# Routing and expert kernel: slot and weight instructions spread over two steps, and ScalarE's first copies moved ahead

## The chip, the cores and the metric

One NeuronCore of a Trainium2 chip. The metric is the device time of one execution in microseconds; the kernel before has a median of 2190.77 us over 3 runs.

## The reference

Two transformer layers on 8192 tokens (16 batches of 512) of 128 numbers, float32. The change lies in the second layer:

```
x = layernorm(x + attention1(x))          # causal, 16 heads, width 8 each for the values
dist = sqrt(max(|x - centroid|^2, 1e-12))  # 8 experts
w, sel = top_k(dist, 2); w = softmax(w)
out = sum over the two chosen e of  w * ((silu(x Wg[e] + bg[e]) * (x W1[e] + b1[e])) W2[e] + b2[e])
x = layernorm(x + out)
```

## The kernel before

The program runs in four stages with a barrier between them: `layer0`, `attention1`, `experts1`, `combine1`. Every engine has its own queue, written out by hand and worked through in order; engines wait for one another on semaphores (`when` is a wait that is left out for a count of zero).

`attention1` goes through 256 steps, one for each batch b (16) and head h (16). In a step, PE multiplies scores of the four blocks of queries (`scores`, 128x512 first, so its start marks the step's), DVE masks them and takes the maximum (`mask_and_max`), ACT takes the exponential (`exponentials`), PE transposes the probabilities (`turn`, into `ps_t`), ACT copies the transposed tile as float16 (`copy_lead`, `leadT`) and DVE keeps what that left out (`take_rest`, `restT`), and PE multiplies both with the values (`weighted_values`). The values are split into three parts by POOL (`split_values`, a head ahead). `take_rest(.., 0)` of a step is the first thing that DVE does in the step after, and PE's `turn` may not overwrite a `ps_t` before DVE has read it.

The tokens of a finished batch, called a group g, are routed to experts while later batches compute. `steps` calls `route(g, h)` on each engine at the end of step h of batch g + 1, and with h + 16 in batch g + 2. The routing of a group is a chain over all engines:

- h = 2 to 8: the projection, the layer norm (`inverse` on POOL, `norm3` on ACT into `rows0`).
- h = 9 to 11: squared distances, tops and their indices on DVE; `make_rows` (rows of the second choice and the tokens' numbers) and `distances` (the root, by a power) on POOL; `pick` on DVE.
- h = 12: PE counts the picks (`count`, into `ps_r`), ACT takes the exponential `r_wexp`.
- h = 13: POOL makes `r_wden`; DVE makes the places in the experts' lists (`find_places`: `place`, `base`, `masked`, `slot`, `slot_idx`) and the first weight (`first_weights`, a reciprocal into `rows0`).
- h = 14: POOL makes the second weight (`second_weights`) and begins to scatter rows to the experts' lists in DRAM (`scatter`, an indirect DMA of 128 rows), two in each of four steps, 14 to 17; group 14 sends four at a time.

The routing of group 15, and the end of that of group 14, runs alone after the last step; then DVE makes the tables `tile_expert` and `tile_row`.

`experts1` goes through 136 tiles of 128 rows. SP loads a tile's rows (`row_in`), PE transposes them, ACT copies the transpose (`copy_xT`), PE multiplies with the gate and the up weights, ACT applies silu, DVE multiplies both (`e_hid`), PE multiplies down, DVE adds and POOL scatters the result. The weights of a tile's expert are copied into a buffer, half by DVE, half by ACT (`copy_up`, two tiles ahead), from a place that is read from `tile_expert`. The table that silu needs is loaded by an instruction of ACT's queue of its own, which stands ahead of the first function that is not in the table in use.

Of the kernel before, what the change touches and what calls it, by code (L numbers as in the profile page):

```python
# [18 lines left out]
ACT = mybir.ActivationFunctionType  # L19
# [776 lines left out]
def attention1(nc, sh, wp, wpT, bp, bv1, cT, keep, routing, expert_loads):  # L796
# [11 lines left out]
    S, B, NG = sh.seq, sh.blocks, sh.batches  # L808
# [7 lines left out]
    with ExitStack() as ctx:  # L816
# [130 lines left out]
        with nc.Block() as block:  # L947
# [24 lines left out]
            def _(pool):  # L972
# [95 lines left out]
                def scatter(g, places):  # L1068
                    pool.wait_ge(slots_ready, g + 1)
                    wait_alone(pool, rows_ready, 3 * (g + 1), pool_passed)  # L1070
                    wait_alone(pool, weight_ready, 2 * (g + 1), pool_passed)
                    for n in places:
                        r, i = n // B, n % B
                        pool.indirect_dma_start(  # L1074
                            out=rows_dram[:, :], out_offset=bass.IndirectOffsetOnAxis(ap=slot_idx[:, n:n + 1], axis=0),
                            in_=blk(rows[r], i, ROW), in_offset=None).then_inc(scattered, 16)
# [8 lines left out]
                def route(g, h):  # L1085
                    if h == 2:
                        bias_x2T(g)
                    if h == 5:
                        inverse(g, 0)
                    if h == 8:  # L1090
                        inverse(g, 1)
                    if h == 10:
                        make_rows(g)
                    if h == 11:
                        distances(g)
                    if h == 13:
                        denominators(g)
                    if h == 14:
                        second_weights(g)
                    at_once = 4 if g == NG - 2 else 2  # L1100
                    if 14 <= h < 14 + 2 * B // at_once:
                        scatter(g, range(at_once * (h - 14), at_once * (h - 13)))

                def route_alone(g, h):
                    if g == NG - 1 or (g == NG - 2 and h >= H):
# [243 lines left out]
            def _(dve):  # L1349
# [132 lines left out]
                def pick(g):  # L1482

                    dve.wait_ge(pick_step, PICK * g + 2 + 2 * B)
                    dve.tensor_copy(top_idxf[:, :], top_idx[:, :]).then_inc(pick_step, 1)
                    dve.wait_ge(pick_step, PICK * g + 3 + 2 * B)
                    when(dve, place_step, PLACE * g)
                    dve.sem_inc(passed_dve, 1)
                    by_rank = [P, 2, B, E]
                    dve.tensor_tensor(picked[:, :].rearrange("p (r i e) -> p r i e", r=2, e=E),  # L1490
                                      iota[:, :].rearrange("p (r i e) -> p r i e", r=2, e=E),
                                      by_tile(top_idxf, 8)[:, :, 0:2].rearrange("p i r -> p r i").unsqueeze(3)
                                      .to_broadcast(by_rank), ALU.is_equal).then_inc(pick_step, 1)
                    dve.wait_ge(pick_step, PICK * (g + 1))
                    when(dve, place_ps, g)
                    dve.sem_inc(passed_dve, 1)
                    dve.tensor_tensor(picked16[:, E:(B + 1) * E], blk(picked, 0, B * E), blk(picked, 1, B * E), ALU.add)\
                       .then_inc(picked_ready, 1)

                def find_places(g):  # L1500

                    dve.wait_ge(place_ps, g + 1)
                    when(dve, place_step, PLACE * g)
                    dve.sem_inc(passed_dve, 1)
                    dve.tensor_tensor(by_tile(place, E), ps_r[:, 0:B * E].rearrange("p (i c) -> p i c", c=E),
                                      base[:, :].unsqueeze(1).to_broadcast([P, B, E]), ALU.add)\
                       .then_inc(place_step, 1)
                    dve.wait_ge(place_step, PLACE * g + 1)
                    dve.tensor_tensor(base[:, :], base[:, :], ps_r[:, B * E:(B + 1) * E], ALU.add)\
                       .then_inc(place_step, 1)  # L1510
                    dve.tensor_tensor(masked[:, :].rearrange("p (r n) -> p r n", r=2),
                                      place[:, :].unsqueeze(1).to_broadcast([P, 2, B * E]),
                                      picked[:, :].rearrange("p (r n) -> p r n", r=2), ALU.mult)\
                       .then_inc(place_step, 1)
                    dve.wait_ge(place_step, PLACE * g + 3)
                    dve.tensor_reduce(slot[:, :], by_tile(masked, E), AX_X, ALU.add).then_inc(place_step, 1)
                    dve.wait_ge(place_step, PLACE * (g + 1))
                    when(dve, scattered, 16 * 2 * B * g)
                    dve.sem_inc(passed_dve, 1)
                    dve.tensor_copy(slot_idx[:, :], slot[:, :]).then_inc(slots_ready, 1)  # L1520

                def first_weights(g):
                    dve.wait_ge(wden_ready, g + 1)
                    when(dve, scattered, 16 * 2 * B * g)
                    dve.sem_inc(passed_dve, 1)
                    dve.reciprocal(by_tile(rows[0], ROW)[:, :, P], wden[:, :]).then_inc(weight_ready, 1)

                def route(g, h):
                    if h == 4:
                        moments_of(g, 0)  # L1530
                        if g == NG - 1:
                            moments_of(g, 1)
                    if h == 5:
                        scale(g, 0)
                    if h == 7 and g < NG - 1:
                        moments_of(g, 1)
                    if h == 8:
                        scale(g, 1)
                    if h == 9:
                        square_distances(g)  # L1540
                        find_tops(g)
                    if h == 10:
                        find_indices(g)
                    if h == 11:
                        pick(g)
                    if h == 13:
                        find_places(g)
                        first_weights(g)
                steps(step, route)(dve)


# [40 lines left out]
def experts1(nc, sh, weights, ident, routing, results):  # L1592
# [8 lines left out]
    with ExitStack() as ctx:  # L1601
        def sb(name, shape, dt=F32):
            return ctx.enter_context(nc.sbuf_tensor(name, shape, dt))
# [8 lines left out]
        row_out = [sb(f"row_out{r}", [P, P]) for r in range(R)]  # L1612
        xT = [sb(f"e_xT{j}", [P, P]) for j in range(2)]
        wide = [sb(f"e_wide{w}", [P, WIDE]) for w in range(W)]
        silu = [sb(f"e_silu{j}", [CH, C * P]) for j in range(2)]
        hid = [sb(f"e_hid{j}", [CH + 1, C * P]) for j in range(2)]

# [30 lines left out]
        with nc.Block() as block:  # L1648
# [87 lines left out]
            @block.scalar  # L1736
            def _(act):
                def copy_xT(u, r):
                    n = R * u + r
                    act.wait_ge(xT_ps, n + 1)  # L1740
                    when(act, up_ps, n - 1)
                    act.activation(xT[r % 2][:, :], ps_x[:, 0:P], ACT.Copy, scale=2.0).then_inc(xT_sb, 1)

                def apply_silu(u, r):
                    n = R * u + r
                    act.wait_ge(gate_ps, n + 1)
                    when(act, hid_ready, C * (n - 1))
                    for c in range(C):
                        act.activation(silu[r % 2][:, c * P:(c + 1) * P], ps_g[r % 2][0:CH, c * P:(c + 1) * P],  # L1749
                                       ACT.Silu, bias=wide[r % W][0:CH, HID + c:HID + c + 1])\  # L1750
                           .then_inc(silu_ready, 1)

                def copy_up(u, r, e):
                    n = R * u + r
                    when(act, up_ps, n - W + 1)
                    when(act, hid_ready, C * (n - W + 1))
                    act.copy(wide[r % W][:, HALF:WIDE], wide_sb[:, bass.ds(e * WIDE + HALF, HALF)]).then_inc(up_copied, 1)

                def step(u, r, alive):
                    if alive(-1):  # L1760
                        copy_xT(*back(u, r, -1))
                    if alive(0):
                        apply_silu(u, r)
                    if alive(-2):
                        ahead = back(u, r, -2)
                        copy_up(*ahead, expert_of(mybir.EngineType.Activation, *ahead))
                copy_xT(0, 0)
                for r in range(2):
                    copy_up(0, r, expert_of(mybir.EngineType.Activation, 0, r))
                steps(step)  # L1770

            @block.vector
# [255 lines left out]
```

## Time and profile before

| | before |
|---|---|
| median of 3 runs | 2190.77 us (2188.96 to 2191.76) |
| profiled execution, its own time | 2186.65 us |
| its span, first to last instruction | 2184.9 us |
| PE, DVE, ACT, POOL busy | 93%, 81%, 72%, 49% |
| mean granted clock of PE | 0.975 |
| attention, first to last scores | 536.8 to 1802.4 us of the span |
| experts, first to last transposed rows copied | 1844.1 to 2126.9 us |

Busy shares are means over four stages that differ. The attention loop is the longest of them; what a change there is worth is read from the time that a step takes, and from what ended the waits in it.

### The profile page before, as it was taken

The numbers are of one execution on the slowest core, as the hardware profiler recorded it, in microseconds if no ns is written. First come the engines' busy times: TensorE is split into PE (matmuls) and PEld (weight loads), VectorE is DVE, ScalarE is ACT, GpSimd is POOL, SyncE is SP. The second block draws the span as 40 slices with busy tenths as digits, with TensorE's granted clock in tenths as the row PEclk, the third lists the DMA queues.
The fourth block names the chain that finished last, engine by engine and source line by source line (L and its number), as shares of the span: only waits on it lengthen the run. The fifth ranks groups of instructions, "written<-read, shape, count | busy, mean of one in ns | idle before, by whom it ended". The sixth has DMA issues, their size and how long they took to land. (4 is left out here: it accounts for less than half of the span.)

```text
span 2184.9 us, 59761 instructions
## 1 busy us (share of the span) xinstructions
PE 2037.5 (93%) x16112; PEld 1524.8 (70%) x16112; DVE 1778.6 (81%) x5918; ACT 1563.4 (72%) x3951; POOL 1060.6 (49%) x2184
## 2 busy tenths in 40 slices
PE   7999999997999999999999999999999993999990
PEld 5666666664776776676676677677677663999990
DVE  7999999992888888888888888888888884777765
ACT  3666566665888877887887887887878782777774
POOL 6777878783124344334334334434434435444445
PEclk9999999998999999999999999999999996999995
DMA  2000000000000000000000000000200001222227
GB/s 77 23 29 22 29 22 29 24 24 23 2 2 12 2 12 12 4 9 11 7 7 12 9 4 12 12 2 11 89 2 12 12 3 42 64 65 64 67 59 231
DMA packets 63632, 62.84 MB, mean 29 GB/s; under 512 B 9834, under 2 KB 58613, under 8 KB 62855
## 3 DMA queue, kind: packets, MB, share of 16 engines
q1 hardware_dynamic: 54906, 42.64, 6.5%
q0 software_dynamic: 8448, 16.93, 2.2%
q8 instruction: 121, 1.98, 0.4%
q14 instruction: 157, 1.29, 0.2%
HBM read 33.17 MB, written 22.69 MB: 26 GB/s over the span
## 5 line engine op out<-in xcount | busy, mean ns | idle before, releaser
L1368 DVE SCALAR_TENSOR_TENSOR restT<-ps_t,leadT 128x512 f16<-128x512 f32 (+1 forms) x768 | 458.9, 597 | 136.5 <-ACT leadT L1295 106.4
L1295 ACT ACTIVATE leadT<-ps_t 128x512 f16<-128x512 f32 (+1 forms) x768 | 402.2, 524 | 134.4 <-PE ps_t L1169 133.4
L1152 PE MATMUL ps_s<-xT_all,qm 128*128 128x512 f32 (+1 forms) x1024 | 489.9, 560 | 0.8 <-ACT qm L1276 0.8
L1169 PEld LDWEIGHTS ps_t<-ident,p 128*128 128x128 f32 x2560 | 315.4, 141 | 234.0 <-issue 169.4
L1169 PE MATMUL ps_t<-ident,p 128*128 128x128 f32 x2560 | 413.5, 276 | 8.1 <-DVE restT L1368 6.1
L1286 ACT ACTIVATE p<-ps_s,neg_max 128x512 f32<-128x512 f32 (+1 forms) x512 | 325.6, 636 | 80.8 <-DVE neg_max L1358 67.7
L988 POOL CAST v_parts<-v_all 128x36 bf16<-128x36 f32 x256 | 57.3, 224 | 610.2 <-PE ps_o L1183 609.9
L1358 DVE CUSTOM_DVE_ANT_0 ps_s<-ps_s,mask 128x512 f32<-128x512 f32 (+1 forms) x512 | 319.8, 625 | 39.4 <-PE ps_s L1152 38.2
L1152 PEld LDWEIGHTS ps_low<-xT_all,qm 128*128 128x128 f32 x1024 | 194.8, 190 | 135.7 <-issue 122.4
L1143 PE MATMUL ps_qm<-xT_all,m_all 128*128 128x512 f32 x512 | 264.0, 597 | 2.7 <-PEq L766 2.7
L274 POOL TENSOR_TENSOR pv_prod<-probs,kv 128x2048 f32<-128x2048 f32 x64 | 259.5, 4076 | 3.8 <-POOL probs L266 2.3
L1669 POOL DMA_INDIRECT results<-row_out,row_in x136 | 133.6, 983 | 159.3 <-DVE row_out L1800 150.0
L1152 PE MATMUL ps_low<-xT_all,qm 128*128 128x256 f32 (+1 forms) x1024 | 209.0, 327 | 0.0
L1276 ACT ACTIVATE qm<-ps_qm,mb_all 128x512 f32<-128x512 f32 x256 | 176.0, 687 | 44.8 <-PE ps_qm L1143 41.4
L1286 ACT ACTIVATE p<-ps_low,neg_max 128x256 f32<-128x256 f32 (+1 forms) x512 | 187.9, 427 | 0.1
L1358 DVE CUSTOM_DVE_ANT_0 ps_low<-ps_low,mask 128x256 f32<-128x256 f32 (+1 forms) x512 | 177.2, 386 | 12.6 <-PE ps_low L1152 1.8
L1790 DVE SCALAR_TENSOR_TENSOR e_hid<-e_ps_u,e_wide,e_silu 114x128 f32<-114x128 f32 x408 | 118.3, 345 | 57.8 <-ACT e_silu L1749 57.2
L542 ACT ACTIVATE gated<-ps_y,gates 128x128 f32<-128x128 f32 x512 | 141.4, 372 | 31.0 <-DVE gates L705 29.3
L1183 PE MATMUL ps_o<-v_parts,leadT 128*128 128x27 bf16 x2560 | 161.5, 175 | 0.9 <-DVE restT L1368 0.5
L1183 PE MATMUL ps_o<-v_parts,restT 128*128 128x27 bf16 x2560 | 160.6, 174 | 0.0
L1074 POOL DMA_INDIRECT rows_dram<-rows,slot_idx x128 | 128.8, 1007 | 63.8 <-issue 50.3
L1749 ACT ACTIVATE e_silu<-e_ps_g,e_wide 114x128 f32<-114x128 f32 x408 | 120.0, 365 | 52.0 <-PE e_ps_g L1702 52.0
(231 smaller groups left out, 4144.2 us busy)
## 6 DMA issues: line engine op xcount, KB each, us to landing
row_in<-rows_dram SPq DMA_DIRECT2D x136, 65.0 KB
y<-results SPq DMA_DIRECT2D x16, 512.0 KB, 5.2
xT<-in_xT SPq DMA_DIRECT2D x32, 128.0 KB, 2.1
xres<-in_xT SPq DMA_DIRECT2D x32, 128.0 KB, 2.1
xT_all<-x2T SPq DMA_DIRECT2D x32, 128.0 KB, 2.0
out_x<-x SPq DMA_DIRECT2D x16, 256.0 KB, 3.4
xT_all<-in_wide SPq DMA_DIRECT2D x1, 2760.0 KB
results<-row_out,row_in POOLq DMA_INDIRECT x136
```

The costliest lines, as they stand in the source:

```text
L274: pool.tensor_tensor(tile(pv_prod, a, HH * DH).rearrange("p (g h d) -> p g h d", g=H, d=DH), tile(probs, a, HH).rearrange("p (h g) -> p g ...
L542: last = act.activation(tile(gated[a], e), tile(ps_y[half], e % 4), ACT.Copy, scale=gates[:, a * E + e:a * E + e + 1])
L1143: pe.matmul(ps_qm[:, :], blk(m_all, h), xT_all[:, bass.ds(b * S, S)], start=True, stop=True).then_inc(qm_ps, 1)
L1152: mm = pe.matmul(ps_s[n], qm[j][:, n * P:(n + 1) * P], xT_all[:, bass.ds(b * S, (n + 1) * P)], start=True, stop=True)
L1169: mm = pe.transpose(ps_t[g][:, at + n * P:at + (n + 1) * P], probs[i][:, n * P:(n + 1) * P], ident[:, :])
L1183: mm = pe.matmul(out_ps[:, i, :], part[:, at + n * P:at + (n + 1) * P], v_parts[j][:, n * PARTS * PV:(n + 1) * PARTS * PV], start=(n == 0 ...
L1276: act.activation(qm[j][:, :], ps_qm[:, :], ACT.Identity, bias=mb_all[:, h:h + 1], scale=SCALE).then_inc(qm_sb, 1)
L1286: act.activation(probs[i][:, :], ps_s[i], ACT.Exp, bias=neg_max[:, i:i + 1], scale=-1.0).then_inc(probs_ready[i], 1)
L1295: act.activation(leadT[j][g][:, :], ps_t[g][:, 0:width[g]], ACT.Copy, scale=RAISE)\
L1358: dve.tensor_tensor_reduce(out=ps_s[i], in0=ps_s[i], in1=mask[:, S - n:S], scale=-1.0, scalar=3e38, op0=ALU.add, op1=ALU.min, accum_out=ne ...
L1368: dve.scalar_tensor_tensor(out=restT[j][g][:, :], in0=ps_t[g][:, 0:width[g]], scalar=RAISE, in1=leadT[j][g][:, :], op0=ALU.mult, op1=ALU.s ...
L1669: pool.indirect_dma_start(out=results[:, :], out_offset=bass.IndirectOffsetOnAxis(ap=row_in[r][:, P + 1:ROW].bitcast(U32), axis=0), in_=ro ...
```

## The change

It has three parts. In groups 0 to 13 the last three DVE instructions of `find_places` and `first_weights` (`slot`, `slot_idx`, the reciprocal) stand one step later, h = 14; POOL's `second_weights` and the scatters follow, h = 15 to 18. Groups 14 and 15 keep their steps. In group 15 `distances` stands ahead of `make_rows` on POOL. In `experts1` ACT first runs a silu on one number, which brings the table load to the front, and then the weight copies of tiles 0 and 1; `copy_xT` of tile 0 comes after them.

```diff
--- before.py
+++ after.py
@@ -1089,17 +1089,18 @@
                         inverse(g, 0)
                     if h == 8:
                         inverse(g, 1)
-                    if h == 10:
+                    if h == (11 if g == NG - 1 else 10):
                         make_rows(g)
-                    if h == 11:
+                    if h == (10 if g == NG - 1 else 11):
                         distances(g)
                     if h == 13:
                         denominators(g)
-                    if h == 14:
+                    late = 0 if g >= NG - 2 else 1
+                    if h == 14 + late:
                         second_weights(g)
                     at_once = 4 if g == NG - 2 else 2
-                    if 14 <= h < 14 + 2 * B // at_once:
-                        scatter(g, range(at_once * (h - 14), at_once * (h - 13)))
+                    if 14 + late <= h < 14 + late + 2 * B // at_once:
+                        scatter(g, range(at_once * (h - 14 - late), at_once * (h - 13 - late)))
 
                 def route_alone(g, h):
                     if g == NG - 1 or (g == NG - 2 and h >= H):
@@ -1512,6 +1513,8 @@
                                       place[:, :].unsqueeze(1).to_broadcast([P, 2, B * E]),
                                       picked[:, :].rearrange("p (r n) -> p r n", r=2), ALU.mult)\
                        .then_inc(place_step, 1)
+
+                def keep_slots(g):
                     dve.wait_ge(place_step, PLACE * g + 3)
                     dve.tensor_reduce(slot[:, :], by_tile(masked, E), AX_X, ALU.add).then_inc(place_step, 1)
                     dve.wait_ge(place_step, PLACE * (g + 1))
@@ -1543,8 +1546,11 @@
                         find_indices(g)
                     if h == 11:
                         pick(g)
+                    late = 0 if g >= NG - 2 else 1
                     if h == 13:
                         find_places(g)
+                    if h == 13 + late:
+                        keep_slots(g)
                         first_weights(g)
                 steps(step, route)(dve)
 
@@ -1612,6 +1618,7 @@
         row_out = [sb(f"row_out{r}", [P, P]) for r in range(R)]
         xT = [sb(f"e_xT{j}", [P, P]) for j in range(2)]
         wide = [sb(f"e_wide{w}", [P, WIDE]) for w in range(W)]
+        table_use = sb("e_table_use", [1, 1])
         silu = [sb(f"e_silu{j}", [CH, C * P]) for j in range(2)]
         hid = [sb(f"e_hid{j}", [CH + 1, C * P]) for j in range(2)]
 
@@ -1764,9 +1771,10 @@
                     if alive(-2):
                         ahead = back(u, r, -2)
                         copy_up(*ahead, expert_of(mybir.EngineType.Activation, *ahead))
-                copy_xT(0, 0)
+                act.activation(table_use[:, :], wide_sb[0:1, 0:1], ACT.Silu)
                 for r in range(2):
                     copy_up(0, r, expert_of(mybir.EngineType.Activation, 0, r))
+                copy_xT(0, 0)
                 steps(step)
 
             @block.vector
```

DVE in the loop, group 0, end of step 13 and of step 14 (`neg_max` is the end of the last mask of a step, `restT` the first work of the next). Before:

```order
L1505 TENSOR_TENSOR place<-ps_r,base 128x32
L1509 TENSOR_TENSOR base<-base,ps_r 128x8
L1511 TENSOR_TENSOR masked<-place,r_picked 128x64
L1516 TENSOR_REDUCE slot<-masked 128x8
L1520 CAST slot_idx<-slot 128x8
L1526 RECIPROCAL rows<-r_wden 128x4
L1368 SCALAR_TENSOR_TENSOR restT_1<-ps_t,leadT_1 128x512
...
L1358 ISA neg_max 128x1
L1368 SCALAR_TENSOR_TENSOR restT_0<-ps_t,leadT_0 128x512
```

Now:

```order
L1506 TENSOR_TENSOR place<-ps_r,base 128x32
L1510 TENSOR_TENSOR base<-base,ps_r 128x8
L1512 TENSOR_TENSOR masked<-place,r_picked 128x64
L1369 SCALAR_TENSOR_TENSOR restT_1<-ps_t,leadT_1 128x512
...
L1359 ISA neg_max 128x1
L1519 TENSOR_REDUCE slot<-masked 128x8
L1523 CAST slot_idx<-slot 128x8
L1529 RECIPROCAL rows<-r_wden 128x4
L1369 SCALAR_TENSOR_TENSOR restT_0<-ps_t,leadT_0 128x512
```

Three of six instructions have moved past one step's masks and rests.

POOL in the loop, group 0, from the end of step 16 to step 18, which is step 2 of the batch after next (the four rows of `v_parts` and `v_rest` are one split of the values). Before:

```order
L1074 DMA rows_dram<-rows,slot_idx 67584x130 x2
L988 CAST v_parts<-v_all 128x4x9
L991 TENSOR_TENSOR v_rest<-v_all,v_parts 128x36
L993 CAST v_parts<-v_rest 128x4x9
L995 TENSOR_TENSOR v_parts<-v_rest,v_parts 128x4x9
L1002 TENSOR_TENSOR r_x2T<-xT_all,r_bias 128x512
L988 CAST v_parts<-v_all 128x4x9
```

Now:

```order
L1074 DMA rows_dram<-rows,slot_idx 67584x130 x2
L988 CAST v_parts<-v_all 128x4x9
L991 TENSOR_TENSOR v_rest<-v_all,v_parts 128x36
L993 CAST v_parts<-v_rest 128x4x9
L995 TENSOR_TENSOR v_parts<-v_rest,v_parts 128x4x9
L1002 TENSOR_TENSOR r_x2T<-xT_all,r_bias 128x512
L1074 DMA rows_dram<-rows,slot_idx 67584x130 x2
L988 CAST v_parts<-v_all 128x4x9
```

The last two scatters of a group now stand behind the next group's `r_x2T` and ahead of that step's split.

ACT at the start of `experts1` (`e_wide` is the buffer of the copied weights, `e_xT` the transposed rows). Before:

```order
L1742 ACTIVATE e_xT<-e_ps_x 128x128
L1643 TENSOR_LOAD tile_expert
L1757 ISA
L1757 COPY e_wide<-xT_all 128x345
L1643 TENSOR_LOAD tile_expert
L1757 ISA
L1757 COPY e_wide<-xT_all 128x345
L1742 ACTIVATE e_xT<-e_ps_x 128x128
L1749 ACT_TABLE_LOAD
L1749 ACTIVATE e_silu<-e_ps_g,e_wide 114x128 x3
```

Now:

```order
L1774 ACT_TABLE_LOAD
L1774 ACTIVATE e_table_use<-xT_all 1x1
L1650 TENSOR_LOAD tile_expert
L1764 ISA
L1764 COPY e_wide<-xT_all 128x345
L1650 TENSOR_LOAD tile_expert
L1764 ISA
L1764 COPY e_wide<-xT_all 128x345
L1749 ACTIVATE e_xT<-e_ps_x 128x128 x2
L1756 ACTIVATE e_silu<-e_ps_g,e_wide 114x128 x3
```

The load and the copies, which wait for nothing of this stage, stand ahead of the first copy of transposed rows.

## Rows read from the trace of the kernel before

**Rows 1.** The page, parts 1 and 5: busy shares; one group of PE.

```profile
PE 2037.5 (93%) x16112; PEld 1524.8 (70%) x16112; DVE 1778.6 (81%) x5918; ACT 1563.4 (72%) x3951; POOL 1060.6 (49%) x2184
...
L1169 PE MATMUL ps_t<-ident,p 128*128 128x128 f32 x2560 | 413.5, 276 | 8.1 <-DVE restT L1368 6.1
```

**Rows 2.** Timeline of PE, batch 5: starts of steps 14, 15, 0 and 1.

```profile
1000.93 1.10 PE L1152 MATMUL ps_s<-xT_all,qm 128*128 128x512 f32 x2
...
1006.20 1.10 PE L1152 MATMUL ps_s<-xT_all,qm 128*128 128x512 f32 x2
...
1010.95 1.10 PE L1152 MATMUL ps_s<-xT_all,qm 128*128 128x512 f32 x2
...
1015.65 1.10 PE L1152 MATMUL ps_s<-xT_all,qm 128*128 128x512 f32 x2
```

**Rows 3.** The same, starts of steps 14 and 15: groups 0 and 13.

```profile
683.66 1.10 PE L1152 MATMUL ps_s<-xT_all,qm 128*128 128x512 f32 x2
...
688.88 1.10 PE L1152 MATMUL ps_s<-xT_all,qm 128*128 128x512 f32 x2
...
1715.06 1.10 PE L1152 MATMUL ps_s<-xT_all,qm 128*128 128x512 f32 x2
...
1720.33 1.10 PE L1152 MATMUL ps_s<-xT_all,qm 128*128 128x512 f32 x2
```

**Rows 4.** Timeline of DVE, batch 5, end of step 13: start, us, [idle before].

```profile
1000.94 0.18 DVE L1505 TENSOR_TENSOR place<-ps_r,base 128x32 f32<-128x32 f32 x1
...
1001.24 0.22 DVE L1511 TENSOR_TENSOR masked<-place,r_picked 128x64 f32<-128x64 f32 x1
1001.49 0.22 DVE L1516 TENSOR_REDUCE slot<-masked 128x8 f32<-128x64 f32 x1
...
1002.06 0.18 DVE L1526 RECIPROCAL rows<-r_wden 128x4 f32<-128x4 f32 x1
1002.16 0.69 DVE L1368 SCALAR_TENSOR_TENSOR restT<-ps_t,leadT 128x512 f16<-128x512 f32 x1
```

**Rows 5.** Timeline of DVE, batch 5, ends of steps 14 and 15.

```profile
1006.82 0.69 DVE L1368 SCALAR_TENSOR_TENSOR restT<-ps_t,leadT 128x512 f16<-128x512 f32 x1 [0.51 <-ACT leadT L1295]
...
1010.97 0.14 DVE L1358 DVE_READ_ACCUMULATOR2_ANT neg_max<- 128x1 f32 x1
1011.46 0.69 DVE L1368 SCALAR_TENSOR_TENSOR restT<-ps_t,leadT 128x512 f16<-128x512 f32 x1 [0.36 <-ACT leadT L1295]
```

**Rows 6.** Timeline of POOL, batch 6, steps 1 and 2.

```profile
1019.28 0.96 POOL L1074 DMA_INDIRECT rows_dram<-rows,slot_idx  x1 [0.30 <-issue]
...
1022.00 1.04 POOL L1002 TENSOR_TENSOR r_x2T<-xT_all,r_bias 128x512 f32<-128x512 f32 x1
1025.81 0.22 POOL L988 CAST v_parts<-v_all 128x36 bf16<-128x36 f32 x1 [2.76 <-PE ps_o L1183]
```

**Rows 7.** Timeline of POOL, routing of group 15.

```profile
1821.27 0.61 POOL L1062 COPY rows<-rows 128x512 f32<-128x512 f32 x1 [0.75 <-ACT rows L1327]
...
1822.10 1.65 POOL L1037 TENSOR_TENSOR r_dist<-r_top,r_half 128x8 f32<-128x8 f32 x1
...
1824.73 0.25 POOL L1049 TENSOR_SCALAR r_wden<-r_wexp 128x4 f32<-128x4 f32 x1 [0.57 <-ACT r_wexp L1334]
```

**Rows 8.** Experts' start: a window (length, PE busy, PEld, DVE, ACT, POOL); timelines of PE, ACT.

```profile
1844.87:1850.60 5.73, 5.73 (x33) 5.73 (x34) 1.62 (x6) 4.94 (x13) 0.00 (x0) 0.62 0.28 62
...
1844.86 0.48 PE L1693 MATMUL e_ps_x<-ident,row_in 128*128 128x128 f32 x1 [0.76 <-DMA row_in<-rows_dram]
1845.13 1.49 PE L1702 MATMUL e_ps_g<-e_xT,e_wide 128*114 128x128 f32 x6
...
1849.84 0.83 PE L1720 MATMUL e_ps_y<-v_all,e_hid 115*128 x6
...
1846.14 1.28 ACT L1749 ACT_TABLE_LOAD   x1
1847.43 0.88 ACT L1749 ACTIVATE e_silu<-e_ps_g,e_wide 114x128 f32<-114x128 f32 x3
```

## The prediction

> **What bounds the kernel now.** I read the page first. TensorE (PE) is busy for 93% of the span, and where its transposes of the attention probabilities stand idle, most of that idle time ends with a `restT` of VectorE (DVE) [rows 1]. So PE is the bound, and DVE is the engine that makes it late. The change touches two stages, so I went on stage by stage.
>
> In the attention loop I took the timeline of PE and noted where each step begins, that is, where `scores(b, h, 3)` starts. An undisturbed step takes 1015.65 - 1010.95 = 4.70 us. In batch 5 the step h = 14 takes 1006.20 - 1000.93 = 5.27 and h = 15 takes 1010.95 - 1006.20 = 4.75 [rows 2]. Together they are 0.57 + 0.05 = 0.62 us over the pace. The same step h = 14 takes 5.22 us in the first of the 14 groups concerned and 5.27 in the last [rows 3]; I read all 14: eleven lie within 0.02 of these, three hold 0.1 to 0.4 more.
>
> The timeline of DVE says where this comes from. The six routing instructions at the end of step 13 keep DVE until `restT`, the first work of step 14, starts at 1002.16, 1.22 us after `place` began at 1000.94 [rows 4]. At the end of step 15, where no routing stands, `restT` starts 1011.46 - 1010.97 = 0.49 us after the same point, and 0.36 of that is a wait for ScalarE's `leadT` [rows 5]. So DVE has a window of 0.49 us at the end of a step that costs nothing, and step 13 overruns it by 1.22 - 0.49 = 0.73. PE feels it a little later: its transposes in step 14 must not overwrite a `ps_t` that DVE still reads. The 0.73 of DVE become 0.62 on PE, 0.11 less.
>
> For the experts' start I read the windows view and the timelines of PE and ScalarE (ACT), and for the last group's routing the timeline of GpSimd (POOL).
>
> **Slots and weights, 14 groups.** Nothing is removed. In groups 0 to 13 the reduction into `slot`, the cast into `slot_idx` and the reciprocal go from the end of step 13 to the end of step 14. In step 13 `place`, `base` and `masked` stay. `masked` ends at 1001.24 + 0.22 = 1001.46, 0.52 after `place` began. DVE starts an instruction some 0.08 before the recorded end of the one ahead (the reciprocal ends at 2.06 + 0.18 = 1002.24, `restT` starts at 1002.16) [rows 4], so `restT` could go 0.44 after that point. That fits in the window of 0.49: step 13 overruns by 0 (0.03 if the 0.08 is not given).
>
> In step 14 the three moved ones bring their own length: from `slot` at 1001.49 to `restT` at 1002.16 is 0.67 [rows 4], with the cast's wait for the reduction in it. Over the window of 0.49 that is 0.18. The gain on DVE is 0.73 - 0.18 = 0.55 per group. On PE, if the same 0.11 is absorbed, 0.18 becomes 0.07 and the gain is 0.62 - 0.07 = 0.55 as well. I take 0.55, times 14 = 7.7 us.
>
> The bounds: at best PE absorbs all of the 0.18, and the gain is the whole 0.62, 14 x 0.62 = 8.7. At worst step 14 offers no window at all and pays 0.67, of which PE sees 0.56: 0.06 per group, 0.8 in sum. The nearest row speaks for the window: at the end of step 14 DVE stands idle for 0.51 us today, waiting for `leadT` [rows 5]. What waits behind the moved three is `restT` of the next step, and behind it the mask of the scores and PE's transposes. Their own waits are old by then: the previous group's scatters, and `r_wden`, which POOL makes a step earlier.
>
> **Second weights and scatters, on POOL.** `second_weights` and the eight scatters of a group go one step on, at the same cost. Steps 15, 0 and 1 hold two scatters each, as they do now; the pair of step 14 in effect goes to step 2 of the batch after, behind `r_x2T`. There POOL stands idle for 2.76 us until PE releases the next split of the values; a scatter takes 0.96 with 0.30 ahead of it [rows 6], so two take 2.5. The pair fits, `r_x2T` stays ahead of it, and the work of PE that needs it is not moved. If the cover were gone, the split would come late by what sticks out. Cost 0.
>
> **Last group: `distances` ahead of `make_rows`.** Today `make_rows` holds POOL from 1821.27 to 1822.10, 0.83 us, then comes the power of 1.65 us, and later POOL waits 0.57 for ACT's exponential before `r_wden` [rows 7]. Swapped, the power can start at best 0.83 earlier, but `make_rows` then fills the 0.57 and sticks out by 0.26: a gain of at most 0.57. If the tops that the power waits for come only when POOL gets to it today, it loses 0.26. I take 0, between the two.
>
> **Experts' first tiles, on ACT.** The table load of 1.28 us stands right ahead of the first `e_silu` and ends as that begins, at 1847.43 [rows 8]; the change puts it, with the two weight copies, into the time while rows travel. But PE does not wait for it: after its second transpose, which ended a wait of 0.76 us for the rows' DMA, it is busy 5.73 of 5.73 us [rows 8], through the gate and up matmuls of two tiles and the first down product. The first `e_silu` comes earlier and its reader, the down product, stands behind PE work that nobody moves. I take 0; the bound on the other side is the whole 1.28.
>
> The Trainium skill's page "ScalarE: Activation LUTs", section "What ACT_TABLE_LOAD costs", puts a switch of tables at a load of some 1283 ns and a drain of some 1380, 2.66 us in all. The load agrees with the row; of the drain the row shows nothing, since `e_silu` starts as the load ends. If the page's price stood on the path, it would take 2.66 us instead of my 0.
>
> **The sum.** -7.7 + 0 + 0 + 0 = -7.7. The profiled execution took 2186.65 us, so its like would take 2178.95. It lies 4.1 below the median of the runs, 2190.77; from the median, 2183.1, and I say 2183.
>
> **Rivals.** *The burst is only cut in two and paid twice.* If step 14, now no longer a step in which DVE catches up, has no free window, the three cost 0.4 to 0.67 there. For it: step 15 still shows 0.05 over the pace, so slack is thin. Against it: the idle 0.51 and 0.36. At 0.2 per group the gain is 2.8 us: 2188.
>
> *The table load is on the path after all*, on top of the forecast: 2183.1 - 1.3 = 2181.8. For it: ACT goes straight from load to `e_silu`. Against it: PE has no idle time there.
>
> *Slower: the scatters in step 2.* If the pair there takes much longer than 2.5 us, the splits queued behind it reach PE late. PE reads a split one full step after it was made, so this decides only from some 4.7 us (a step) beyond the idle 2.76; each microsecond past that is paid 14 times, and 1 us over gives 2183.1 + 14 = 2197. Nothing in the rows is that long.
>
> That the change does not do what it says is ruled out by the rows of the order.
>
> **Chances.** Forecast 0.80, paid twice 0.12, table load 0.05, slower 0.03. A measurement of this kernel can tell about 0.2%, 4.4 us, from no change. The forecast and the table load make it faster by more; paid twice falls within: faster 0.85, same 0.12, slower 0.03. The range: from below, the fastest run shown, 2188.96, less 8.7 and 1.3 is 2179; from above it reaches into the case paid twice, a gain of 0.24 per group or 3.3 from the median, 2187.5. Below it lies little, above it the rest of the second case and the slower one, about 0.15.
>
> **What would show it.** In the profile after, PE's step 14 should be near 4.70 and step 15 below 4.85; DVE's `restT` at the end of step 13 should follow `masked` at about its end, some 0.45 to 0.5 after `place` began, and at the end of step 14 start about 0.67 after `slot`. ACT's first `e_silu` should come about 0.8 us earlier against the first transposed rows, when the gate matmuls end, while PE's down product stands as far behind its second transpose as today, 1849.84 - 1844.86 = 4.98 [rows 8]. I am wrong if step 14 takes over 5.0 us, or if the steps in which the scatters now stand grow.

## The result and the profile after

The changed kernel took 2182.49 us (median of 6 runs, 2178.79 to 2183.77), the kernel before 2189.86 in the same comparison (6 runs, 2186.11 to 2191.76). The ratio is 0.9965, 95% interval 0.9953 to 0.9977: 7.4 us faster.

The stages of the two profiled executions, from the first and last instructions of each stage in the two traces (us):

| stage | before | after | after - before |
|---|---|---|---|
| start to the first queries of `attention1` | 533.96 | 537.39 | +3.43 |
| from there to the last step's first mask | 1267.00 | 1258.98 | -8.02 |
| to the first transpose in `experts1` | 42.66 | 42.78 | +0.12 |
| to the end of the experts' last scatter | 290.98 | 291.61 | +0.63 |
| to the end | 50.32 | 49.98 | -0.34 |

The sum is -4.18, though the loop alone gives -8.02. The first stage runs the same code in both kernels; it comes back under the experiments.

The page of after, parts 1 and 5, to be set against [rows 1]: busy shares, and the transposes, with PE's idle time ahead of them.

```profile
PE 2037.9 (93%) x16112; PEld 1529.7 (70%) x16112; DVE 1777.5 (82%) x5918; ACT 1565.1 (72%) x3952; POOL 1058.1 (49%) x2184
...
L1170 PE MATMUL ps_t<-ident,p 128*128 128x128 f32 x2560 | 412.5, 275 | 3.3 <-DVE restT L1369 1.5
```

PE's busy time is the same to 0.4 us, and the idle time ahead of its transposes that `restT` ended has gone from 6.1 to 1.5.

The place of the wait is the first transpose behind the four `ps_low` of a step. Timeline of PE of before, batch 5, steps 13 and 14:

```profile
999.33 0.82 PE L1152 MATMUL ps_low<-xT_all,qm 128*128 128x256 f32 x4
999.99 0.27 PE L1169 MATMUL ps_t<-ident,p 128*128 128x128 f32 x1
...
1004.05 0.81 PE L1152 MATMUL ps_low<-xT_all,qm 128*128 128x256 f32 x4
1005.21 0.33 PE L1169 MATMUL ps_t<-ident,p 128*128 128x128 f32 x1 [0.34 <-DVE restT L1368]
```

In step 13 the transpose starts 0.66 after `ps_low` began, in step 14 it starts 1.16 after, 0.50 later, when `restT` lets it go. In step 14 of after it is 0.65 again. Of the 0.50 the row shows 0.34 as idle; the last section comes back to the rest.

Timeline of PE of after, batch 5: the starts of steps 14, 15, 0 and 1, as in [rows 2].

```profile
1001.96 1.10 PE L1153 MATMUL ps_s<-xT_all,qm 128*128 128x512 f32 x2
...
1006.66 1.10 PE L1153 MATMUL ps_s<-xT_all,qm 128*128 128x512 f32 x2
...
1011.38 1.10 PE L1153 MATMUL ps_s<-xT_all,qm 128*128 128x512 f32 x2
...
1016.13 1.10 PE L1153 MATMUL ps_s<-xT_all,qm 128*128 128x512 f32 x2
```

Step 14 takes 4.70, step 15 takes 4.72 and step 0 takes 4.75, 14.17 together. Before, the same three took 1015.65 - 1000.93 = 14.72, so this batch has become 0.55 shorter.

Timeline of DVE of after, ends of steps 13 and 14 in batch 5, against [rows 4, 5]:

```profile
1001.98 0.18 DVE L1506 TENSOR_TENSOR place<-ps_r,base 128x32 f32<-128x32 f32 x1
...
1002.44 0.69 DVE L1369 SCALAR_TENSOR_TENSOR restT<-ps_t,leadT 128x512 f16<-128x512 f32 x1
...
1006.68 0.21 DVE L1519 TENSOR_REDUCE slot<-masked 128x8 f32<-128x64 f32 x1
...
1007.35 0.69 DVE L1369 SCALAR_TENSOR_TENSOR restT<-ps_t,leadT 128x512 f16<-128x512 f32 x1
```

At the end of step 13 `restT` starts 0.46 after `place`, inside the window of 0.49; at the end of step 14 it starts 1007.35 - 1006.68 = 0.67 after `slot`, 0.18 over it.

Timeline of POOL of after, step 2 of batch 6, against [rows 6]: the pair of scatters that now stands there.

```profile
1022.49 1.04 POOL L1002 TENSOR_TENSOR r_x2T<-xT_all,r_bias 128x512 f32<-128x512 f32 x1
1023.68 1.01 POOL L1074 DMA_INDIRECT rows_dram<-rows,slot_idx  x1 [0.15 <-issue]
1025.00 0.96 POOL L1074 DMA_INDIRECT rows_dram<-rows,slot_idx  x1 [0.30 <-issue]
1026.29 0.22 POOL L988 CAST v_parts<-v_all 128x36 bf16<-128x36 f32 x1 [0.34 <-PE ps_o L1184]
```

Of the idle 2.76 the pair has used all but 0.34. The split behind it still starts when PE releases it, not when POOL is done.

Routing of group 15 on POOL of after, against [rows 7]:

```profile
1817.13 1.65 POOL L1037 TENSOR_TENSOR r_dist<-r_top,r_half 128x8 f32<-128x8 f32 x1 [1.32 <-DVE r_top L1476]
...
1819.20 0.61 POOL L1062 COPY rows<-rows 128x512 f32<-128x512 f32 x1
...
1820.04 0.25 POOL L1049 TENSOR_SCALAR r_wden<-r_wexp 128x4 f32<-128x4 f32 x1
```

The power no longer waits behind `make_rows` but for the tops, 1.32 us, and `make_rows` stands in front of `r_wden`. Counted from DVE's first index of the tops, the power starts at 0.04 after and at 0.29 before, `r_wden` at 2.95 and 2.92, and the first scatter at 5.21 and 5.15.

Experts' start of after, against [rows 8]: a window from PE's second transpose to just past the start of the down product (length, busy time of PE, PEld, DVE, ACT, POOL, granted clock, DMA share, GB/s), and timelines of PE and ACT.

```profile
1840.25:1845.98 5.73, 5.73 (x27) 5.73 (x28) 1.15 (x4) 2.98 (x10) 0.00 (x0) 0.50 0.26 61
```

```profile
1839.15 0.48 PE L1700 MATMUL e_ps_x<-ident,row_in 128*128 128x128 f32 x1 [20.07 <-DMA row_in<-rows_dram]
1840.24 0.48 PE L1700 MATMUL e_ps_x<-ident,row_in 128*128 128x128 f32 x1 [0.61 <-DMA row_in<-rows_dram]
...
1845.84 1.00 PE L1727 MATMUL e_ps_y<-v_all,e_hid 115*128 x6
...
1836.26 1.28 ACT L1774 ACT_TABLE_LOAD   x1 [16.74 <-PEq L947]
1842.03 0.88 ACT L1756 ACTIVATE e_silu<-e_ps_g,e_wide 114x128 f32<-114x128 f32 x3 [1.00 <-PE e_ps_g L1709]
```

The table load lies in the wait for the first rows, and the first `e_silu` now waits for PE. It starts 1842.03 - 1839.15 = 2.88 us after the first transpose; before it was 3.80. Its reader on DVE gains nothing by that. Timeline of DVE of after:

```profile
1843.47 0.87 DVE L1798 SCALAR_TENSOR_TENSOR e_hid<-e_ps_u,e_wide,e_silu 114x128 f32<-114x128 f32 x3 [4.80 <-PE e_ps_u L1715]
```

`e_hid` now waits for PE's up product and starts 1843.47 - 1840.24 = 3.23 after the second transpose; before, released by `e_silu`, it started 3.24 after it.

The down product starts 1845.84 - 1840.24 = 5.60 behind the second transpose, not 4.98, with PE busy throughout both times. The granted clock in the window is 0.50, all of it the lower level (1.2 GHz); in [rows 8] it was 0.62.

### The profile page after: what moved, and what is told of

Same layout as the page of the kernel before. It is cut to its first block and busy times, and to the rows that moved or that the text cites. A ratio compares the mean times of both kernels' runs of the same rounds, so it can differ in the third digit from the quotient of the medians.

```text
span 2180.7 us, 59762 instructions
## 1 busy us (share of the span) xinstructions
PE 2037.9 (93%) x16112; PEld 1529.7 (70%) x16112; DVE 1777.5 (82%) x5918; ACT 1565.1 (72%) x3952; POOL 1058.1 (49%) x2184
## 5 line engine op out<-in xcount | busy, mean ns | idle before, releaser
L1153 PEld LDWEIGHTS ps_s<-xT_all,qm 128*128 128x128 f32 x1024 | 154.1, 190 | 3.4 <-ACT qm L1277 2.3
```

Source lines behind the costliest of these rows:

```text
L1153: mm = pe.matmul(ps_s[n], qm[j][:, n * P:(n + 1) * P], xT_all[:, bass.ds(b * S, (n + 1) * P)], start=True, stop=True)
```

## The experiments

The theory: at the end of each step DVE has a free window of 0.49 us, and what a burst of routing instructions takes beyond it is paid by PE, less 0.11. The rivals are named with each experiment. The kernels of the first four ran beside 29 runs of the kernel before (2188.8 us), the others beside 15 (2188.9).

**Only the loop's part.** The change without the last group's swap and without ACT's new order:

```diff
@@ steps, POOL @@
+                    late = 0 if g >= NG - 2 else 1
-                    if h == 14:
+                    if h == 14 + late:
                         second_weights(g)
...
@@ steps, DVE @@
                     if h == 13:
                         find_places(g)
+                    if h == 13 + late:
+                        keep_slots(g)
                         first_weights(g)
```

> Only the loop part of the change: slot, slot_idx and the reciprocal one step later in groups 0 to 13, the scatters with them. The window theory (0.49 us at the end of a step are free for VectorE, what sticks out is paid): PE's step 14 takes 4.70, step 15 4.72 and the step after 4.75, 0.55 us per group less than before, 7.7 us in all, ratio 0.9965, the whole of what the change gives. The rival, that the first tiles of the experts give a part: about 6.4 us here and 1.3 in the other run.

Measured: 2179.39 us, ratio 0.9957 (0.9944 to 0.9969). PE's steps 14, 15 and 0 take 4.70, 4.72 and 4.75 in the median of the batches, and the loop 1258.89, against 1258.98 of the whole change. As far as the totals can tell, the loop's part is the whole gain.

**Only ACT's order at the experts' start.**

```diff
-                copy_xT(0, 0)
+                act.activation(table_use[:, :], wide_sb[0:1, 0:1], ACT.Silu)
                 for r in range(2):
                     copy_up(0, r, expert_of(mybir.EngineType.Activation, 0, r))
+                copy_xT(0, 0)
```

> Only ScalarE's table load and first weight copies ahead of the transposed rows. The theory that PE has no idle time there: 0, ratio 1.000, the first silu about 0.8 us nearer to the first transposed rows, the first down product as far from the second transpose as the clock makes it (4.98 us in the profile before, 5.60 in that after). The rival, table load on the path: 1.3 us less. A second rival, that the 5.60 comes from the new order: the down product lies 5.6 behind the second transpose here too.

Measured: ratio 0.9997 (0.9988 to 1.0006), loop 1266.83 as before. Window and timeline of PE of this kernel, from the second transpose to the down product:

```profile
1843.74:1848.82 5.08, 5.08 (x26) 5.08 (x27) 1.15 (x4) 2.32 (x9) 0.00 (x0) 0.55 0.23 57
```

```profile
1843.74 0.48 PE L1694 MATMUL e_ps_x<-ident,row_in 128*128 128x128 f32 x1 [0.50 <-DMA row_in<-rows_dram]
...
1848.82 0.83 PE L1721 MATMUL e_ps_y<-v_all,e_hid 115*128 x6
```

With the same order on ACT as in after, the down product stands 5.08 behind the second transpose, at a clock of 0.55. The run of the loop's part alone shows the reverse: it has ACT's old order, and there the down product stands 5.60 behind, at a clock of 0.50. The changed kernel run once more has 5.40 at 0.52. So the 5.60 is not the order's doing but the clock's. A clock of 0.55 over 5.08 us means 10% of it, 0.51 us, at the upper level; were that at the lower one, it would take twice as long, 5.08 + 0.51 = 5.59, the 5.60 that after shows at a clock of 0.50.

**Only POOL's part: scatters and second weights a step on, DVE as before.**

```diff
-                    if h == 14:
+                    if h == 14 + late:
                         second_weights(g)
-                    if 14 <= h < 14 + 2 * B // at_once:
+                    if 14 + late <= h < 14 + late + 2 * B // at_once:
```

> Only GpSimd's second weights and scatters one step later, VectorE's six instructions still at the end of step 13. If the place of the scatters neither helps nor hurts: 0, ratio 1.000, step 14 of PE at 5.27 as before. If scatters beside VectorE's burst made it long, or if the pair behind r_x2T delays PE, step 14 gets shorter, or step 2 longer than 5.13.

Measured: ratio 0.9997 (0.9987 to 1.0006); steps 14, 15, 0 at 5.28, 4.75, 4.70, step 2 at 5.14, loop 1267.13. The scatters cost nothing in their new steps, and bring nothing by themselves.

**All six instructions at the end of step 14**, none left in step 13:

```diff
-                    if h == 13:
+                    if h == 13 + late:
                         find_places(g)
                         first_weights(g)
```

> All six of VectorE's instructions one step later together, at the end of step 14, in groups 0 to 13. If the length of the burst is what costs: the 0.57 us move from PE's step 14 to its step 15, which takes 5.27, and the time stays as before, ratio 1.000. The rival, that step 13 was a bad place and step 14 a good one: 7 us less, ratio 0.9965.

Measured: ratio 0.9994 (0.9984 to 1.0003). Timeline of PE, starts of steps 14, 15 and 0:

```profile
1004.70 1.10 PE L1153 MATMUL ps_s<-xT_all,qm 128*128 128x512 f32 x2
...
1009.40 1.10 PE L1153 MATMUL ps_s<-xT_all,qm 128*128 128x512 f32 x2
...
1014.68 1.10 PE L1153 MATMUL ps_s<-xT_all,qm 128*128 128x512 f32 x2
```

Step 14 takes 4.70 now and step 15 takes 5.28: the excess has gone one step on and kept its size. Later is not what helps.

**One and five:** `place` alone stays in step 13.

```diff
                        .then_inc(place_step, 1)
+
+                def keep_slots(g):
                     dve.wait_ge(place_step, PLACE * g + 1)
                     dve.tensor_tensor(base[:, :], base[:, :], ps_r[:, B * E:(B + 1) * E], ALU.add)\
...
                     if h == 13:
                         find_places(g)
+                    if h == 13 + late:
+                        keep_slots(g)
                         first_weights(g)
```

> Of the six routing instructions of groups 0 to 13 only `place` stays in step 13; the other five stand at the end of step 14. Theory (what counts is the length of the burst over a free window of 0.49 us): the five take from `base` at about 1001.16 to `restT` at 1002.16 in the trace of before, 1.00 us, so step 14 overruns by 0.51 on DVE and PE sees 0.40; gain 0.62 - 0.40 = 0.22 us a group, 3.1 us in all, ratio to before near 0.9986. The excess stands in PE's step 15, near 5.1 us, with step 14 at 4.70. Rival (it is enough that two steps share the six, whatever the cut): as the change, 7.7 us, ratio near 0.9965, step 15 near 4.75.

Measured: 2185.36 us, ratio 0.9981 (0.9972 to 0.9990). Timelines of DVE (end of step 14) and PE (starts of steps 15 and 0):

```profile
1006.23 0.16 DVE L1512 TENSOR_TENSOR base<-base,ps_r 128x8 f32<-128x8 f32 x1
...
1007.24 0.69 DVE L1369 SCALAR_TENSOR_TENSOR restT<-ps_t,leadT 128x512 f16<-128x512 f32 x1
...
1006.22 1.10 PE L1153 MATMUL ps_s<-xT_all,qm 128*128 128x512 f32 x2
...
1011.28 1.11 PE L1153 MATMUL ps_s<-xT_all,qm 128*128 128x512 f32 x2
```

The five take 1007.24 - 1006.23 = 1.01, which is 0.52 over the window; step 15 takes 5.06 and step 0 takes 4.75, 0.41 over the pace. The loop is 1264.02, 2.98 shorter than before. The interval of the ratio keeps out both 0.9965 and 1: what counts is how long each piece is. The kernels then lie on one line (medians of the batches; overrun of DVE, what PE pays): before 0.73 and 0.63, all six late 0.74 and 0.63, one and five 0.52 and 0.41, after 0.18 and 0.07. In these four PE pays the overrun less 0.10 to 0.11.

**The earlier routing spread too**, built on the changed kernel:

```diff
+                    alone = g >= NG - 2
-                    if h == 10:
+                    if h == (10 if alone else 11):
                         find_indices(g)
-                    if h == 11:
+                    if h == (11 if alone else 12):
                         pick(g)
+                    if h == (11 if alone else 13):
+                        add_picks(g)
-                    if h == 13:
+                    if h == (13 if alone else 15):
                         find_places(g)
-                    if h == 13 + late:
+                    if h == (13 if alone else 16):
                         keep_slots(g)
```

> Built on the changed kernel: in groups 0 to 13 the earlier DVE instructions of the routing are spread too, one piece to a step (square 9, tops 10, indices 11, copy and compare of the pick 12, sum of the picks 13, places 15, slots and reciprocal 16), and what hangs on them on PE, ACT and POOL follows (distances 12, exponential 13, count and denominators 14, second weights 17, scatters 17 to 20). Theory (each step of DVE has its own free window of about 0.49 us, and every overrun is paid by itself): the overruns that the trace of after still shows in PE's steps 10 and 12, about 0.2 and 0.27 us over the pace, mostly go; 14 x (0.3 to 0.45) = 4 to 6 us below the changed kernel, which runs beside it, ratio to the kernel before near 0.994. Rival (the excess of steps 10 and 12 is not DVE's): the time of the changed kernel, ratio near 0.9965, and those steps as long as in it. A second rival (scatters as late as step 20 hold back the next group's normalised rows): a longer step 4 or 5, which gives the gain back.

> The changed kernel once more, unedited, beside the others of this call: ratio near 0.9965. Every theory expects the same; it is the mark against which the spread of all pieces is read.

Measured: 2174.82 us (2170.15 to 2175.13), ratio to before 0.9927 (0.9913 to 0.9941); the changed kernel beside it 2181.32, ratio 0.9960 (0.9947 to 0.9974). The intervals lie apart: this version beats both kernels. Its loop takes 1252.01, 6.97 less than that of after, somewhat above the 4 to 6 expected. Timelines of DVE (ends of steps 12 and 13) and PE (starts of steps 11 to 13):

```profile
995.37 0.18 DVE L1486 CAST r_top_idxf<-r_top_idx 128x32 f32<-128x32 uint32 x1
...
995.89 0.68 DVE L1369 SCALAR_TENSOR_TENSOR restT<-ps_t,leadT 128x512 f16<-128x512 f32 x1
...
1000.07 0.19 DVE L1500 TENSOR_TENSOR picked<-r_picked 128x32 bf16<-128x32 f32 x1
1000.54 0.69 DVE L1369 SCALAR_TENSOR_TENSOR restT<-ps_t,leadT 128x512 f16<-128x512 f32 x1 [0.28 <-ACT leadT L1296]
...
985.95 1.10 PE L1153 MATMUL ps_s<-xT_all,qm 128*128 128x512 f32 x2
...
990.65 1.10 PE L1153 MATMUL ps_s<-xT_all,qm 128*128 128x512 f32 x2
...
995.35 1.10 PE L1153 MATMUL ps_s<-xT_all,qm 128*128 128x512 f32 x2
```

Timeline of PE of after, starts of steps 12 and 13, and of DVE at the end of step 11:

```profile
992.17 1.10 PE L1153 MATMUL ps_s<-xT_all,qm 128*128 128x512 f32 x2
...
997.26 1.10 PE L1153 MATMUL ps_s<-xT_all,qm 128*128 128x512 f32 x2
...
992.18 0.17 DVE L1486 CAST r_top_idxf<-r_top_idx 128x32 f32<-128x32 uint32 x1
...
993.11 0.68 DVE L1369 SCALAR_TENSOR_TENSOR restT<-ps_t,leadT 128x512 f16<-128x512 f32 x1
```

In after the pick takes 993.11 - 992.18 = 0.93 and step 12 takes 5.09; spread over two steps it takes 0.52 and 0.47, the latter with a wait, and steps 11 and 12 take 4.70 each. In the medians step 10 gives up 0.16, step 11 0.05, step 12 0.39, and steps 15 and 0 0.07 together; step 1 takes 0.03 more and step 14, to which PE's count of the picks has moved from step 12, 0.13. That is 0.51 a group, 14 x 0.51 = 7.1. The expectation had taken only the two largest. Without the count the pick had cost PE 0.39 - 0.13 = 0.26, where it overran the window by 0.93 - 0.49 = 0.44: here PE took in 0.18 and not 0.11, so that part of the sum is no constant. Steps 4 and 5 are as long as in after, so the later scatters hold nothing back.

**Three table loads in place of one**, on the kernel before: what a load costs when it is on the path.

```diff
+                    if (u, r) == (0, 0):
+                        act.activation(table_use[0][:, :], wide_sb[0:1, 0:1], ACT.Silu)
+                        act.activation(table_use[1][:, :], wide_sb[0:1, 0:1], ACT.Exp)
                     if alive(0):
                         apply_silu(u, r)
```

> The kernel before, with a silu and an exponential of one number each put on ScalarE's queue right ahead of the first `e_silu`, so that three table loads stand there in place of one. It shows what a table load costs when it is on the path. Theory (a load costs its 1.28 us and no more, and the first down product has a cover of 1849.84 - 1848.97 = 0.87 us, from the end of `e_hid` to the start of the down product): ScalarE is held 2 x 1.28 + 2 x 0.11 = 2.8 us longer, the first `e_silu` starts 2.8 us later against the first transposed rows, and PE stands idle for about 2.8 - 0.9 = 1.9 us ahead of the first down product, where before it had no idle time. Rival (by the Trainium skill's page "ScalarE: Activation LUTs", section "What ACT_TABLE_LOAD costs", a switch takes 2.66 us with its drain): the first silu starts 5.5 us later and PE stands idle for about 4.7. Second rival (no cover at all): PE idle 2.8. The one look says nothing of 2 us in the total; the rows of PE and ScalarE do.

Measured: 2194.79 us in a single execution, which alone says nothing of a few us. Timelines of ACT and PE, and a window after the stall:

```profile
1850.33 1.28 ACT L1764 ACT_TABLE_LOAD   x1
1851.63 0.20 ACT L1764 ACTIVATE e_table_use<-xT_all 1x1 f32<-1x1 f32 x1
1851.83 1.28 ACT L1765 ACT_TABLE_LOAD   x1
...
1854.63 0.88 ACT L1750 ACTIVATE e_silu<-e_ps_g,e_wide 114x128 f32<-114x128 f32 x3
...
1847.82 0.48 PE L1694 MATMUL e_ps_x<-ident,row_in 128*128 128x128 f32 x1 [19.95 <-DMA row_in<-rows_dram]
...
1856.18 0.93 PE L1721 MATMUL e_ps_y<-v_all,e_hid 115*128 x6 [1.95 <-DVE e_hid L1794]
```

```profile
1857.10:1860.50 3.40, 3.40 (x18) 3.37 (x17) 1.14 (x5) 1.62 (x6) 1.00 (x1) 0.50 0.05 19
```

The first `e_silu` starts 1854.63 - 1847.82 = 6.81 behind the first transpose, 3.01 more than before, and PE stands idle for 1.95. The theory had 2.8 and 1.9; the first rival, with a drain at each load, 5.5 and 4.7; the second, without a cover, 2.8 of idle time. The rows lie nearest to the theory. One load after another starts 1.50 later, 1.28 of it the load and 0.20 the instruction between. The Trainium skill's page "ScalarE: Activation LUTs", section "What ACT_TABLE_LOAD costs", puts a switch at a load of some 1283 ns and a drain of some 1380; the load agrees with these rows, and the drain does not show in them.

So the 0 of the prediction rests on a cover: with one load `e_hid` ends some 0.9 before the down product starts, and what is put on beyond that stalls PE. The cover is as long as PE's clock makes it: with the order of after, `e_hid` ends 1.50 before the down product where the clock from the second transpose on is 0.50, and 0.18 before it where that is 0.66 (the routing spread).

**The first stage, told from the ten profiled executions.** Window from 20 to 45 us, first of after, then of the kernel before (columns as above):

```profile
20.00:45.00 25.00, 20.71 (x104) 16.39 (x103) 17.84 (x28) 5.05 (x15) 16.82 (x10) 0.73 0.04 11
```

```profile
20.00:45.00 25.00, 20.71 (x128) 16.19 (x127) 21.58 (x32) 8.03 (x25) 18.91 (x11) 0.86 0.04 11
```

PE is busy for 20.71 us in both, but the window holds 104 instructions of it in one and 128 in the other. All ten kernels have the same code here. The two with a clock of 0.86 there (before, and ACT's order alone) begin `attention1` at 533.2 to 534.0 us, the one with 0.80 at 535.4, the seven with 0.71 to 0.73 at 537.3 to 538.4. Runs of one kernel differ in the same way: of the twelve of ACT's order alone, five with a mean granted clock of 0.975 took 2185.4 to 2186.5 us, four with 0.971 took 2190.5 to 2191.1. So the first stage's +3.43 is put down to the executions, not to the change.

## Why the prediction was right, and where not

- **Slots and weights, 14 groups: right.** 0.46 after `place` where 0.45 to 0.5 was expected, 0.67 after `slot`, and 0.07 left on PE. The loop gave 8.02 for 7.7. The 0.3 more lies in irregular groups: three had 0.1 to 0.4 more in step 14 before, 0.65 together, which is gone, and the last of the 14 has 0.36 more in step 15 after (5.08); where these come from was not sought. "Paid twice" falls with step 15 at 4.72. The absorbed 0.11, read from one group alone, held in the four kernels of the line above, but not for the pick (0.18).
- **Scatters: right.** Alone they leave every step as it was, 0.34 of the idle time being left; the slower rival is out.
- **Last group's swap: right within 0.1.** 5.21 against 5.15. What the two bounds left open is shown by the power, which now waits for the tops: it comes 0.25 earlier, not 0.83, and `make_rows`, now behind it, takes that back ahead of `r_wden`, which comes 0.03 later.
- **Experts' first tiles: the sum right, one step wrong.** The order gains nothing in the total (0.9997 alone). The first `e_silu` came 0.92 nearer to the first transpose for the forecast 0.8; from the second transpose it went from 2.57 to 1.79, when the gate matmuls end. But the sign named for it, the down product "as far behind its second transpose as today", 4.98, came out as 5.60. The step that failed was to take a distance on PE as fixed by the program, when the window beside it in [rows 8] had a clock of 0.62, so a mix of both levels. Worked out as under the experiments, 0.24 x 5.73 = 1.38 us of that window were at the upper level (its end: the granted clock is 0.50 up to 1849.2 and 1.00 from there), 0.76 of them behind the start of the down product; the other 0.62 make 4.98 + 0.62 = 5.60 at the lower level, the figure that after shows. The size is 0.6 us, below what a total can tell.
- **The base of the sum.** "Its like would take 2178.95" was not met by after's own profiled execution, 2182.46: that of before had begun with the higher clock. The step to the median, by which the forecast was made, came out at 2182.49 for 2183.

## What to carry to other kernels

When one engine is the bound and another serves it step by step, find the free window of the server in an undisturbed step, and cut side work into pieces no longer than that: each piece pays for its own overrun, and a step without side work paid at most 0.05 for its neighbour here. Do so for every step that lies over the pace without work of its own on the bound engine, not only for the worst; the pieces found here were worth 8 us, the smaller ones beside them another 7. And before a distance on the bound engine is taken as fixed, read the granted clock of that stretch.

## What the runs showed of the hardware that was not expected

- PE's idle time understates what waiting costs it. Before, in the window from 541 to 1800 us, PE had 1259.00 - 1252.00 = 7.0 us of idle time, and the page put 6.1 down to `restT`; yet two rounds of spreading took 1267.00 - 1252.01 = 15.0 us out of the loop with PE's instructions the same. The rows of the wait in the section on the result show a part of the reason. Without a wait the transpose starts before the recorded end of `ps_low`, 999.33 + 0.82 - 999.99 = 0.16 before it, and so much of every wait there counts as busy: 0.34 of 0.50 is shown. In step 12 of after the same transpose comes 0.20 late and the trace shows 0.05 of it as idle; in step 10 it comes 0.10 late and none is shown. So a step's time against the pace shows the wait, and idle time only what is left of it. After's window (545 to 1796) has 2.2 idle, and the next 7.0 came from there all the same.

```profile
541.00:1800.00 1259.00, 1252.00 (x10553) 881.51 (x10553) 1067.62 (x4059) 1008.60 (x2125) 475.17 (x1515) 1.00 0.03 11
```

```profile
545.00:1796.00 1251.00, 1248.79 (x10555) 882.59 (x10554) 1066.95 (x4060) 1010.47 (x2127) 473.15 (x1515) 1.00 0.03 11
```

- A stall of PE may cost more than itself. With three table loads PE stood still for 1.95 us, while it was granted 1.00; then, busy again, it was granted 0.50 from 1857.1 to 1860.5 (the window above), and the experts' stage took 294.99 us against 290.98, 4.0 more. By estimate, the stall and half of those 3.4 us, lost to the lower level, make 3.65 of it. The other nine executions have no such stall, and once the clock has risen there, it stays at 1.00 for the rest of the stage. One execution shows the fall; whether it follows from the stall was not tried.
- The clock between 20 and 45 us differs from execution to execution of the same code, and with it the first stage by up to 5 us: more than half of what the change brought.
